# Second layer norm and feed-forward from one product of the transposed residual

### What is the reference?

```python
h = _layernorm(x, axis=-1) * (1 + ca) + sa
x = x + ga * _L0_attn_ref(h, ...)          # top-32 of 64 keys per query and head
h = _layernorm(x, axis=-1) * (1 + cb) + sb
x = x + gb * _L0_ffn_ref(h, ...)           # y = real(ifft(fft(h) @ w)) + bias
```

### What was edited?

X1 is no longer made with tokens on partitions. TensorE makes it transposed (X1T), ScalarE copies it, and one product per 128 tokens with CM = [centring | centring x FS] gives, side by side in one PSUM bank, the centred residual and its feed-forward without the factor 1/std (FS is FF with the scale 1 + cb on its rows). ScalarE sums the squares of the centred half with a running sum, takes Ln and Exp for 1/std, and scales the other half by it (ZR). The output accumulates in PSUM: residual, bias row and attention first (`base`), then ZR by an identity product (`added`). VectorE's moments and GpSimd's shift are gone. The product shares its bank with `norms`, which now waits for ZR and stands behind the third score product; `query_norm` moves to the end of its body, and `gate`, `inverse_norm` and `hebbian` into the next one. CM and the bias row are made once, in the first body, by `ffn_matrices` on TensorE and ScalarE, with two more products on VectorE; the constants grow by a 128 x 128 centring matrix.

```diff
-        X1 = sb("X1", [P, 2, D])
-        stats2 = sb("stats2", [P, 2, 6])
-        mv2 = sb("mv2", [P, 2, 2])
+        X1T = sb("X1T", [P, TOK])
+        CM = sb("CM", [P, B, 2, D])
+        FS = sb("FS", [P, B, D])
+        ROW = sb("ROW", [1, B, D])
+        squared = sb("squared", [P, 2, D])
+        sq2 = sb("sq2", [P, 2])
         lnv2 = sb("lnv2", [P, 2])
         rstd2 = sb("rstd2", [P, 2])
-        minus_mean = sb("minus_mean", [P, 2])
-        shift2 = sb("shift2", [P, 2])
-        XN2 = sb("XN2", [P, 2, D])
-        H2 = sb("H2", [P, TOK])
+        ZR = sb("ZR", [P, 2, D])
...
-        pA = bank[7][:, 0:2 * D].rearrange("p (c d) -> p c d", c=2)
-        pT = bank[7][:, 2 * D:4 * D]
-        pY = bank[7][:, 2 * D:4 * D].rearrange("p (c d) -> p c d", c=2)
+        pX = bank[7][:, 0:TOK]
+        pY = bank[7][:, TOK:2 * TOK].rearrange("p (c d) -> p c d", c=2)
+        pZ = bank[6][:, :].rearrange("p (c m d) -> p c m d", c=2, m=2)
+        pCM = bank[7][:, 0:2 * D].rearrange("p (b d) -> p b d", b=B)
+        pROW = bank[7][0:1, 2 * D:4 * D].rearrange("p (b d) -> p b d", b=B)
...
-                    need(pool, att_ready, k)
+                    need(pool, base_ready, k)
...
-
-            def shift(k):
-                if known(k, SUPERS):
-                    need(pool, rstd2_ready, k + 1)
-                    g.tensor_tensor(shift2[:], minus_mean[:], rstd2[:], ALU.mult).then_inc(shift2_ready, 1)
...
                         squares(w)
+                gate(i - 1)
                 exponent(n, 0)
                 distance(n + 1, 1)
+                hebbian(i - 1)
                 ahead(i, 1)
                 refined(i - 1)
                 exponent(n + 1, 1)
                 scaled(i - 1)
                 distance(n + 2, 2)
-                gate(i)
                 gated(i - 1)
                 ahead(i, 2)
                 exponent(n + 2, 2)
                 distance(n + 3, 3)
                 ahead(i, 3)
-                shift(i - 1)
-                hebbian(i)
...
-            def residual(k):
-                if known(k, SUPERS):
-                    need(act, att_ready, k + 1)
-                    need(act, y_ready, k)
-                    a.activation(X1[:], pA, ACT.Copy).then_inc(x1_copied, 1)
+            def residual_t(k):
+
+                if known(k, SUPERS):
+                    need(act, x1t_ready, k + 1)
+                    need(act, z_ready, k)
+                    a.activation(X1T[:], pX, ACT.Copy).then_inc(x1t_copied, 1)
 
             def rstd(k):
-                if known(k, SUPERS):
-                    need(act, mv2_ready, k + 1)
-                    a.activation(lnv2[:], mv2[:, :, 1], ACT.Ln, bias=eps[:, 0:1]).then_inc(lnv2_ready, 1)
-                    a.activation(minus_mean[:], mv2[:, :, 0], ACT.Copy, scale=-1.0)
+
+                if known(k, SUPERS):
+                    need(act, z_ready, k + 1)
+                    for c in range(2):
+                        ins = a.activation(squared[:, c], pZ[:, c, 0], ACT.Square, accum_out=sq2[:, c:c + 1])
+                    ins.then_inc(sq2_ready, 1)
+                    need(act, sq2_ready, k + 1)
+                    a.activation(lnv2[:], sq2[:], ACT.Ln, bias=eps[:, 0:1], scale=1.0 / D).then_inc(lnv2_ready, 1)
                     need(act, lnv2_ready, k + 1)
                     a.activation(rstd2[:], lnv2[:], ACT.Exp, scale=-0.5).then_inc(rstd2_ready, 1)
 
-            def normed(k):
-
-                if known(k, SUPERS):
-                    need(act, shift2_ready, k + 1)
+            def normed_ff(k):
+
+                if known(k, SUPERS):
+                    need(act, rstd2_ready, k + 1)
+                    need(act, y_ready, k)
                     for c in range(2):
-                        ins = a.activation(XN2[:, c], X1[:, c], ACT.Identity, bias=shift2[:, c:c + 1],
-                                           scale=rstd2[:, c:c + 1])
-                    ins.then_inc(xn2_ready, 1)
-
-            def modulate(k):
-                if known(k, SUPERS):
-                    need(act, xt2_ready, k + 1)
-                    b = k // SB
-                    a.activation(H2[:], pT, ACT.Identity, bias=mod[:, 3, b:b + 1],
-                                 scale=mod[:, 4, b:b + 1]).then_inc(h2_ready, 1)
+                        ins = a.activation(ZR[:, c], pZ[:, c, 1], ACT.Copy, scale=rstd2[:, c:c + 1])
+                    ins.then_inc(zr_ready, 1)
+
+            def ffn_matrices():
+
+                act.wait_ge(ffn_product, 1)
+                for b in range(B):
+                    a.activation(CM[:, b, 0], co("centre"), ACT.Copy)
+                    a.activation(CM[:, b, 1], pCM[:, b], ACT.Copy)
+                a.activation(ROW[:], pROW, ACT.Copy).then_inc(ffn_copied, 1)
...
                 scores(n + 1, 1)
                 weights_t(n - 1, 3, i - 1)
                 ln_distance(n, 0)
-                normed(i - 2)
+                residual_t(i - 2)
                 distance(n, 0)
 
                 left_out(n, 0)
+                inverse_norm(i - 1)
                 weigh(n, 0)
                 denominator(i - 1)
                 scores(n + 2, 2)
@@ -657,27 +660,27 @@
                     softplus(1)
                 weights_t(n, 0, i)
                 ln_distance(n + 1, 1)
-                query_norm(i)
+                rstd(i - 2)
                 distance(n + 1, 1)
 
                 left_out(n + 1, 1)
-                modulate(i - 2)
                 weigh(n + 1, 1)
+                normed_ff(i - 2)
                 scores(n + 3, 3)
+                if i == 0:
+                    ffn_matrices()
                 weights_t(n + 1, 1, i)
-                result(i - 2)
                 ln_distance(n + 2, 2)
                 values(i)
                 distance(n + 2, 2)
 
                 left_out(n + 2, 2)
-                residual(i - 1)
-                inverse_norm(i)
                 weigh(n + 2, 2)
+                result(i - 2)
                 scores(n + 4, 0)
                 weights_t(n + 2, 2, i)
                 ln_distance(n + 3, 3)
...
-                    v.tensor_tensor(FF[:, b], bank[5][:, 0:D], gates[:, 1, b], ALU.mult)
+                    then(v.tensor_tensor(FF[:, b], bank[5][:, 0:D], gates[:, 1, b], ALU.mult))
+                    v.tensor_tensor(FS[:, b], FF[:, b], mod[:, 4, b:b + 1].to_broadcast([P, D]), ALU.mult)
...
 
-            def take8(r, u, between=None):
...
-                if between is not None:
-                    moments_out(between)
...
-            def moments(k):
-                if known(k, SUPERS):
-                    need(dve, x1_copied, k + 1)
-                    for c in range(2):
-                        v.bn_stats(stats2[:, c], X1[:, c]).then_inc(stats2_found, 1)
-
-            def moments_out(k):
-                if known(k, SUPERS):
-                    dve.wait_ge(stats2_found, 2)
-                    v.bn_aggr(mv2[:, 0], stats2[:, 0])
-                    v.bn_aggr(mv2[:, 1], stats2[:, 1]).then_inc(mv2_ready, 1)
-                    dve.sem_clear(stats2_found)
...
                     take8(0, 3)
-                moments(i - 1)
-                if more:
-                    take8(1, 3, i - 1)
-                else:
-                    moments_out(i - 1)
-                if more:
+                    take8(1, 3)
                     take8(2, 3)
                     take8(3, 3)
...
-            def attention(k):
-
-                if known(k, SUPERS):
-                    need(pe, x1_copied, k)
-                    need(pe, out_ready, k)
-                    t.matmul(pA, ident, X[:, 2 * k:2 * k + 2, :], start=True, stop=False)
-                    need(pe, o_ready, k + 1)
-                    for c in range(2):
-                        last = t.matmul(pA[:, c], O[:, c * P:(c + 1) * P],
-                                        DEC[:, k // SB], start=False, stop=(c == 1))
-                    last.then_inc(att_ready, 1)
-
-            def normed_t(k):
-                if known(k, SUPERS):
-                    need(pe, xn2_ready, k + 1)
+            def ffn_matrices():
+
+                for b in range(B):
+                    t.matmul(pCM[:, b], co("centre"), FS[:, b], start=True, stop=True)
+                for b in range(B):
+                    t.matmul(pROW[:, b], mod[:, 3, b:b + 1], FF[:, b], start=True, stop=False)
+                    last = t.matmul(pROW[:, b], co("row0")[:, 0:1], FB[:, b], start=False, stop=True)
+                last.then_inc(ffn_product, 1)
+
+            def residual_t(k):
+
+                if known(k, SUPERS):
                     need(pe, out_ready, k)
                     for c in range(2):
-                        last = t.transpose(pT[:, c * P:(c + 1) * P], XN2[:, c], ident)
-                    last.then_inc(xt2_ready, 1)
-
-            def feed_forward(k):
+                        t.matmul(pX[:, c * P:(c + 1) * P], X[:, 2 * k + c, :], ident, start=(c == 0), stop=False)
+                    need(pe, o_ready, k + 1)
```

(67 more changed lines are left out.)

### What does the profiler show before the change?

One profiled execution on the slowest core, in us unless ns is written; L12 is line 12 of the kernel. 1 busy time (PEld: TensorE's weight loads), 2 busy tenths in 40 slices (PEclk: granted clock), 3 DMA queues, 4 the chain that ended last, 5 costly groups with the idle time before them and its releaser, 6 DMA issues.

```text
span 420.3 us, 16111 instructions
## 1 busy us (share of the span) xinstructions
PE 296.4 (71%) x5530; PEld 227.4 (54%) x5530; DVE 377.8 (90%) x3280; ACT 276.3 (66%) x729; POOL 256.2 (61%) x357
## 2 busy tenths in 40 slices
PE   3866656787876868685858687877768686858363
PEld 3523445565655656564737465656556565647253
DVE  4999999999989899999999999999999989999500
ACT  2684765676675768576767676776767586766632
POOL 2245456757675858575766757675758575856440
PEclk9989689689698989798988989898989898988786
DMA  8300000000000000000000000000000000000000
GB/s 267 78 0 3 2 2 3 2 3 16 4 13 3 15 5 14 2 10 8 4 15 2 15 3 16 4 15 2 15 5 15 2 15 2 12 7 2 15 15 12
DMA packets 9234, 6.75 MB, mean 16 GB/s; under 512 B 448, under 2 KB 8768, under 8 KB 9152
## 3 DMA queue, kind: packets, MB, share of 16 engines
q1 hardware_dynamic: 8576, 4.20, 3.6%
q10 hardware_dynamic: 576, 1.52, 1.0%
HBM read 3.62 MB, written 2.10 MB: 14 GB/s over the span
## 4 chain that ended last, share of the span: by engine, by line
PE 38%; DVE 27%; ACT 21%; POOL 7%; issue 6%; DMA 1%; POOLq 0%; ACTq 0%; DVEq 0%
DVE R L834 12%; PE bank L1026 8%; PE bank L1032 7%; PE bank L1012 7%; DVE top L829 7%; ACT U L546 5%; POOL Y L356 3%; PE bank L1072 3%; ACT WT L563 2%; ACT Y L540 2%; PE bank L969 2%; PE bank L1074 2%; PE bank L1073 2%; ACT H L631 2%; DVE stats L843 2%
## 5 line engine op out<-in xcount | busy, mean ns | idle before, releaser
L834 DVE MATCH_REPLACE8 R<-top,R 128x67 f32<-128x67 f32 x768 | 154.9, 215 | 0.0
L829 DVE MAX8 top<-R 128x8 f32<-128x67 f32 x768 | 117.3, 216 | 0.0
L356 POOL TENSOR_TENSOR Y<-Y,U 128x268 f32<-128x268 f32 x64 | 48.2, 753 | 89.5 <-ACT U L546 89.5
L1012 PE MATMUL bank<-CO,W 128*128 128x128 f32 x256 | 46.3, 309 | 53.3 <-ACT W L557 53.3
L343 POOL TENSOR_TENSOR A<-Q,HM 128x512 f32<-128x512 f32 x64 | 68.6, 1072 | 3.6 <-DVE HM L734 3.6
L1012 PEld LDWEIGHTS bank<-CO,W 128*128 128x128 f32 x256 | 30.6, 153 | 59.8 <-ACT W L557 57.0
L834 DVE MATCH_VALUE_LOAD R<-top,R 128x8 f32 x768 | 61.7, 80 | 0.0
L563 ACT ACTIVATE WT<-bank 128x512 f32<-128x512 f32 x64 | 38.2, 597 | 33.1 <-PE bank L1012 31.3
L557 ACT ACTIVATE W<-Y 128x268 f32<-128x268 f32 x64 | 27.4, 428 | 39.5 <-POOL Y L356 39.5
L834 DVE MATCH_REPLACE8 R<-first,S 128x67 f32<-128x67 f32 x256 | 51.6, 215 | 0.0
L546 ACT ACTIVATE U<-R,eps 128x268 f32<-128x268 f32 x64 | 33.6, 525 | 25.6 <-DVE R L834 24.8
(11 more groups left out here) (129 smaller groups left out, 617.8 us busy)
## 6 DMA issues: line engine op xcount, KB each, us to landing
X<-x SPq DMA_DIRECT2D x8, 256.0 KB, 7.6
out<-OUT SPq DMA_DIRECT2D x16, 128.0 KB, 1.8
CO<-consts ACTq DMA_DIRECT2D x1, 537.5 KB, 6.7
WE<-weights ACTq DMA_DIRECT2D x1, 449.0 KB, 4.4
WE<-weights ACTq DMA_DIRECT2D x1, 433.5 KB, 7.3
CO<-consts ACTq DMA_DIRECT2D x1, 64.0 KB, 5.2
```

What stands on the lines that cost most here:

```text
L356: g.tensor_tensor(Y[:, u % 2], Y[:, u % 2], U[:, u % 2], ALU.add).then_inc(exponent_ready, 1)
L829: v.max(found[:, k], src[:, u % 2, k]).then_inc(top8_found, 1)
L834: v.match_replace(R[:, u % 2, k], found[:, k], src[:, u % 2, k], TAKEN).then_inc(marked if r < ROUNDS - 1 else group_taken, 1)
L1012: last = t.transpose(pW[u % 2][:, k], W[:, u * GB + k], ident)
```

### What were the times without the change?

| | |
|---|---|
| time, median of 3 (us) | 421.43 (421.31 to 421.81) |
| profiled execution: its time, its span (us) | 422.04, 420.3 |
| VectorE busy | 377.8 us, 90% |
| TensorE matmul busy | 296.4 us, 71% |
| ScalarE busy | 276.3 us, 66% |
| GpSimd busy | 256.2 us, 61% |
| chain that ended last | PE 38%, DVE 27%, ACT 21%, POOL 7%, issue 6% |
| granted TensorE clock, mean | 0.885 of full speed |

### Did it help?

New time over old: 1.006, so slower.

| | before | after |
|---|---|---|
| median (us) | 421.69 (421.07 to 423.32, 14 runs) | 424.28 (421.74 to 427.48, 14 runs) |
| ratio | | 1.006 (95%: 1.0039 to 1.0081) |
| profiled execution: time, span (us) | 422.04, 420.3 | 422.22, 420.4 |
| granted TensorE clock, mean | 0.885 | 0.921 |

The kernel became 0.6% slower. The profiled execution of after is one of its quicker ones (422.22 against the median of 424.28), so the two traces account for almost equal spans.

A forecast was written before the change was run, and what follows sets the result against it. The prediction took a loop through ScalarE, GpSimd and TensorE, not VectorE, to bound the round. Rounds +5.5, first round with moments -1.2, end -3 and set-up +1.5 gave about +3: 423 us, between 401 and 432.

The forecast's parts named there:

- a loop of ScalarE, GpSimd and TensorE: In the steady rounds: this loop, which needs no moments, was expected to bound the round instead of VectorE, at 22.5 us.
- VectorE's relief: In each steady round: 0.83 us of waiting for X1 and 0.49 of statistics go; VectorE alone would allow about 20.8.
- The centring product: On TensorE between the context and the next scores: two 256-column products at 0.43 us each, adding 0.87 a round.
- The norms' and the values' wait for ZR: In each steady round: the norms, and behind them the values, wait for ZR, adding an estimated 0.2 us on ScalarE's path.
- The running sum: In ScalarE's squares: read-outs at 0.19 us apiece, so the new rstd is no shorter than the query norm it replaces there.
- A round: Steady round: 22.5 us, 0.4 longer (0.87 + 0.2 - 0.7 for the path leaving X1 and three VectorE passes); +5.5 in fourteen.
- The set-up and the first rounds: At the start: set-up adds about 1.5 us for the matrices; the first round with moments loses 1.2.
- The end: From O to the output copy, 8.8 us: loses statistics, shift, transposition and four of six products, about 3.

### Why was the prediction right, and where its terms were off?

The forecast was 423 us, a little slower; measured were 424.28 and a ratio of 1.006 (1.0039 to 1.0081). The direction was held only weakly, at a chance of 0.51 against 0.40 for faster. The main cause is the one that was named: the change took VectorE's moments out of the round, but lengthened a loop of ScalarE, GpSimd and TensorE by the centring product and the norms, which now stand on TensorE ahead of what ScalarE needs next, so that this loop sets the round and VectorE waits for it. In the changed kernel VectorE idles 20.8 us in fourteen waits for copied scores. With two exchanges of order on TensorE, so that the centring product no longer stands ahead of the next scores and the norms no longer ahead of the values, the same work took 404.52 us, 19.8 less, and VectorE's wait for scores fell to 1.8 us.

- *VectorE's relief is real.* With the moments left out of the kernel before, it took 403.48 us instead of 422.05. The Trainium skill (Perfetto Trace Analysis, Identifying the Most-Contended Engine) would optimise the engine with the highest occupancy first. That run agrees, with VectorE at 90% and 18.6 us gained; the change shows that it holds only as long as no other loop grows.
- *The centring product was put at 0.87 us a round, two products of 256 columns.* It held back the scores by 0.96, and the part of the round that holds it grew by 0.88 where the clock was the same. With it moved behind the next transposition the kernel took 411.9 us, 12.4 less.
- *The norms' and the values' wait for ZR was put at 0.2 more on the path.* The part of the round that holds it grew by 0.15 us, so the size was near. What held the values was something else: TensorE did not stand idle for ZR, but the norms' own products took 0.97 ahead of the values, and ScalarE stood idle 0.88. Little of this came on, because before, ScalarE had waited 1.02 us just ahead of that place for TensorE's transposition. With the values ahead of the norms the kernel took 414.59 us, 9.7 less. The small net cost of a wait does not say how much there is to gain by taking it away.
- *The running sum was said to keep the norm's part no shorter than the query norm that it replaces.* Its read-outs took 0.20 us each, as forecast from 0.19. But they are not the cause: with both orders exchanged they were all there at 404.52 us.
- *A round was put at 22.5 us, 0.4 above before, +5.5 in fourteen.* After has 22.51 on average, but before has 22.41, so the two traces show only 14 x 0.1 = 1.4 us. The round of 22.13 that the forecast started from is one of those in which TensorE's transposition of the fourth group ran at a granted clock of 1.00. At that clock a round went from 22.11 to 22.42, which is 0.3 and near the forecast, and makes some 4.3 us in fourteen rounds. The other 2.9 were lost again in the comparison: in the profiled execution of before nine of the fourteen rounds had a slower transposition (0.86 to 1.12 us instead of 0.66), in that of after three. The forecast had no term for this.
- *The set-up and the first rounds were put at +1.5 - 1.2 = +0.3.* Measured was +2.2 at the second round's fourth group. In the first body TensorE waited for the last small ScalarE result (it ended at 47.74 us, the first product started at 47.84) before it made the two matrices and the bias row, and ScalarE then stood idle 4.17 us for TensorE. With them made in the second body that round's fourth group came 0.5 us earlier and the time was 423.88, no measurable gain. So this is the term that was mis-sized most, and where 1.7 of its 2.2 us come from stays open.
- *The end was put at -3.* From GpSimd's last product (O) to the copy of the output it went from 8.8 to 5.8 us; the stretch from the last fourth group to O gave 0.5 more.

In the traces this sums to +2.2 + 1.4 - 3.5, about +0.1, as the spans show (420.3 and 420.4). At the same clock in all fourteen rounds it would be +2.2 + 4.3 - 3.5, about +3 by estimate. The medians differ by 2.6, and twelve of the fourteen executions of the changed kernel took longer than the profiled one. The forecast's sum of +2.8 came so near partly by luck: its rounds were too dear by 1.2 and its end by 0.5, and its first rounds too cheap by 1.9. What the other executions spend is not seen in a trace.

### What carries over to other kernels?

Taking work off the busiest engine pays only down to the next loop. Follow one round through the in-order lists of the other engines, with the mean durations of the trace, and place each new operation where its engine waits anyway: with the same products in another order on TensorE the kernel took 19.8 us less, and its rounds were VectorE's own 20.93 us. When the change is in, look first at what the relieved engine now waits for; here one row named the copy of scores, and the two idle times on ScalarE named the products to move. And list all rounds before taking one as the measure: here they came in two lengths, half a microsecond apart, more than the change itself put on a round.

### What did the runs show of the hardware that was not expected?

The time of the changed kernel goes loosely with TensorE's granted clock from one execution to the next. With CM and the bias row made in the second body, the four executions at a mean of 0.933 of full speed took 421.0 to 421.4 us, and the five at 0.910 to 0.915 took 425.4 to 426.9. The kernel after shows the like at its ends, 421.74 at 0.933 and 426.80 and 427.48 at 0.915, but not between them: 423.77 at 0.917 and 424.62 at 0.926. The kernel before, in sixteen executions at 0.875 to 0.897, took 421.1 to 423.2, a narrower band.

Inside a trace it matters where a stretch at the lower of the two levels (1.2 of 2.4 GHz) falls. The four products that transpose the fourth group's weights took 0.66 us at a granted clock of 1.00 and 1.12 at 0.50, and the rounds with the longer time were longer in both kernels (22.63 against 22.11 before, 22.83 against 22.42 after). The context is made of two sets of 64 products on the transposed weights. In after, one set took 2.11 us at 0.50 (from 132.77 us) and another 2.12 at 1.00 (from 112.23), and the round that had the former took 22.40 us, no more than the others. TensorE's idle time just ahead of the transposition was the same whichever level followed (2.88 us in before, 2.05 in after), so these rows do not say what decides. That the slower executions had more of the slow transpositions is argued; none of them was traced.

Over 40 to 52 us the granted clock was 0.51 in after and 0.72 in before, the third column from the end (stretch, its length, busy time of PE, PEld, DVE, ACT and POOL, clock, DMA share, GB/s). First after, then before:

```profile
40.00:52.00 12.00, 5.12 (x21) 3.40 (x21) 11.93 (x100) 5.01 (x11) 2.41 (x3) 0.51 0.01 1
```

```profile
40.00:52.00 12.00, 6.45 (x59) 4.70 (x60) 11.93 (x103) 8.35 (x19) 4.34 (x6) 0.72 0.01 1
```

TensorE was busy 5.1 of 12 us there in after and 6.5 in before; the new wait of the first body was followed by matrix products at half clock. The first four of them took 1.19 us at a granted clock of 0.50, and 0.61 at 1.00 where they were made in the second body.
